# GpSimd without its wait for VectorE's lower part, in a graph layer on one core

## What was changed

The wait of GpSimd for VectorE's low part at the head of each step is taken out. The order of GpSimd's operations stays, and so does every other wait: for ScalarE's scaled products in `fold`, for its high part of x, for its high part of the mix. No other engine's instructions change.

```diff
             for w in range(-1, TILES + 1):
-                if w < TILES and 0 <= burst_at(w) < PAIRS:
-
-                    pool.wait_ge(lo_done, burst_at(w) + 1)
                 if 0 <= w + 1 < TILES:
                     fold(w + 1)
                 if w + 9 < TILES:
```

## The program it belongs to

```python
node = h @ W1                                   # 8192x128 @ 128x16
hw = jnp.einsum('nc,kcf->nkf', h, W2)           # 16 products of 128x128
x = jnp.einsum('nk,nkf->nf', node, hw)          # the mix: 16 scaled terms for each node
x = adj @ x                                     # 8192x8192 @ 8192x128
x = jax.nn.relu(x + node @ b)
out = layernorm(h + x)
```

## The kernel as it stood

| | before |
|---|---|
| median of 3 runs | 915.25 us (914.76 to 915.56) |
| the profiled execution's own time | 914.87 us |
| its span in the profile | 913.1 us |
| TensorE busy | 900.3 us (99%) |
| VectorE busy | 859.4 us (94%) |
| ScalarE busy | 726.4 us (80%) |
| GpSimd busy | 278.5 us (30%) |
| chain that ended last, TensorE's share | 94% |

### One profiled run, no edit

How to read it: one execution, slowest core, us unless ns; L and a number is a source line. 1 busy time by engine, 2 the same in 40 slices (tenths; PEclk the granted TensorE clock), 3 DMA queues, 4 the chain that set the end, 5 groups by cost and what they waited for, 6 DMA issues and landing times.

```text
span 913.1 us, 13053 instructions
## 1 busy us (share of the span) xinstructions
PE 900.3 (99%) x3983; PEld 737.9 (81%) x3983; DVE 859.4 (94%) x1424; ACT 726.4 (80%) x1263; POOL 278.5 (30%) x258
## 2 busy tenths in 40 slices
PE   7999999999999999999999999999999999999997
PEld 4788888888888888888888888888888888888886
DVE  7999999999999999999999999889999999999997
ACT  6788888887877777778777777777788788788785
POOL 5754465464324426244346242222000000000000
PEclk9999999999999999999999999999999999999999
DMA  8067767687877777787877777878999999999992
GB/s 339 24 243 258 290 256 277 260 317 277 322 289 301 295 291 294 289 309 282 296 284 303 285 308 280 319 276 334 392 394 387 411 403 402 402 407 402 407 399 95
DMA packets 44997, 283.05 MB, mean 310 GB/s; under 512 B 4992, under 2 KB 5632, under 8 KB 12160
## 3 DMA queue, kind: packets, MB, share of 16 engines
q1 hardware_dynamic: 42192, 277.96, 78.6%
q10 hardware_dynamic: 2736, 4.26, 1.2%
HBM read 278.00 MB, written 4.19 MB: 309 GB/s over the span
## 4 chain that ended last, share of the span: by engine, by line
PE 94%; DVE 2%; ACT 2%; issue 1%; POOL 1%; DMA 0%; DVEq 0%; ACTq 0%; POOLq 0%
PE bank L816 25%; PE bank L811 25%; PE bank L813 25%; PE bank L776 6%; PE bank L781 6%; PE bank L786 6%; PE bank L868 1%; DVE part L580 1%; PE bank L750 1%; ACT scaled L417 1%; ACT hi_ring L447 0%; PE bank L856 0%; DMA acc_sb<-W 0%; DVE lo_ring L530 0%; DVE parts L548 0%
## 5 line engine op out<-in xcount | busy, mean ns | idle before, releaser
L530 DVE TENSOR_TENSOR lo_ring<-a_ring,hi_ring 128x1024 fp32r<-128x1024 f32 x512 | 611.6, 1234 | 35.1 <-ACT hi_ring L447 34.4
L447 ACT CAST hi_ring<-a_ring 128x1024 fp32r<-128x1024 f32 x511 | 530.0, 1059 | 114.2 <-PE bank L816 113.4
L811 PE MATMUL bank<-hi_ring,mix_lo 128*128 128x512 f32 x1018 | 397.5, 390 | 0.0
L813 PE MATMUL bank<-hi_ring,mix_hi 128*128 128x512 f32 x1018 | 396.2, 389 | 0.0
L816 PE MATMUL bank<-lo_ring,mix_hi 128*128 128x512 f32 x1018 | 313.6, 389 | 0.1
L816 PEld LDWEIGHTS bank<-lo_ring,mix_hi 128*128 128x128 f32 x1018 | 191.0, 188 | 40.5 <-DVE lo_ring L530 0.6
L811 PEld LDWEIGHTS bank<-hi_ring,mix_lo 128*128 128x128 f32 x1018 | 191.1, 188 | 39.2
L813 PEld LDWEIGHTS bank<-hi_ring,mix_hi 128*128 128x128 f32 x1018 | 191.1, 188 | 39.2
L349 POOL TENSOR_TENSOR scaled<-scaled 128x512 f32<-128x512 f32 x64 | 83.4, 1304 | 334.7 <-DVE lo_ring L530 332.8
L417 ACT ACTIVATE scaled<-bank,node 128x128 f32<-128x128 f32 x512 | 146.0, 372 | 25.9 <-POOL folded_sum L354 12.7
L776 PE MATMUL bank<-w_hi,xT_hi 128*128 128x512 f32 x256 | 101.1, 395 | 5.7 <-ACT scaled L417 3.3
(11 more groups left out here) (58 smaller groups left out, 283.6 us busy)
## 6 DMA issues: line engine op xcount, KB each, us to landing
a_ring<-adj SPq DMA_DIRECT2D x256, 1024.0 KB, 5.2
xT<-x_cols SPq DMA_DIRECT2D x16, 256.0 KB, 5.0
x_blk<-x_rows SPq DMA_DIRECT2D x16, 256.0 KB, 5.4
out<-o_sb ACTq DMA_DIRECT2D x15, 256.0 KB, 7.5
acc_sb<-W SPq DMA_DIRECT2D x4, 256.0 KB, 4.1
out<-o_sb ACTq DMA_DIRECT2D x1, 128.0 KB, 1.7
acc_sb<-W ACTq DMA_DIRECT2D x1, 64.0 KB, 3.1
acc_sb<-b ACTq DMA_DIRECT2D x1, 64.0 KB, 3.5
```

The costliest lines, as they stand in the source:

```text
L447: nc.scalar.copy(hi_ring[:, x % RING], a_ring[:, i % AR, 2 * (x % 2):2 * (x % 2) + 2]).then_inc(hi_done, 1)
L530: nc.vector.tensor_tensor(lo_ring[:, x % RING], a_ring[:, i % AR, 2 * (x % 2):2 * (x % 2) + 2], hi_ring[:, x % RING], ALU.subtract).then_i ...
L811: nc.tensor.matmul(sums, mix_lo[:, slot(t + n)], hi_ring[:, s, n], start=(x == first[u] and n == 0), stop=False)
L813: nc.tensor.matmul(sums, mix_hi[:, slot(t + n)], hi_ring[:, s, n], start=False, stop=False)
```

## On the chip

The edit hardly moved the run time (+0.24%).

| | before | after |
|---|---|---|
| median of 10 runs each | 914.71 us (914.41 to 915.58) | 917.32 us (916.85 to 917.56) |
| ratio after to before | | 1.0024, 95% interval 1.0016 to 1.0033 |
| the profiled execution's own time | 914.87 us | 917.0 us |
| its span in the profile | 913.1 us | 915.3 us |
| TensorE busy | 900.3 us | 900.4 us |

The kernel became slower by 0.24%. TensorE does the same work in a span that is 2.1 us longer (915.27 less 913.14 us), and VectorE's sum of busy time is no larger. So the difference is in idle time of TensorE, and has to be found by place.

What follows compares the result with a forecast made beforehand. The prediction took TensorE to bound the kernel where the change acts. It summed 915.25 us less 0 to 0.5 us from the opening, and predicted 915.0 us, between 914.0 and 917.5 us.

Steps and rivals of the forecast that it cites:

- TensorE is the bound, and GpSimd's long wait is off the path: From 200 to 300 us TensorE is busy all 100 us; GpSimd's 332.8 us wait over 54 tiles only idles GpSimd.
- The opening gives at most 0.5 us: In the opening, where TensorE lost 7.3 us, removing the wait saves at most 0.5 us, as it begins near its end.
- The sum would start at most 0.3 us sooner, so that the pattern on VectorE stays nearly as it is: Around 495 us GpSimd's addition, beside the combining, starts at most 0.3 us earlier without the wait; VectorE's pattern stays nearly unchanged.
- The other side: an addition that holds up a low part, at every tile, 948 us: Slower case: additions of 1.31 us hold up VectorE's low parts at every tile, adding 33 us; in part, one in six.

## Afterwards

### Why the prediction was wrong

The main cause: without the wait, GpSimd's addition of 1.3 us starts when ScalarE has scaled the products that it sums. In three places, near 54, 155 and 192 us, that was in front of a low part (a block of the adjacency less its rounded copy) that VectorE had still to do before its combining (adding the other eight products to GpSimd's sum). Each of these low parts took 2.32 us instead of 1.22. VectorE had nothing to spare there, TensorE waited for its combining or its low part, and lost 0.75, 0.9 and 0.45 us. That is 2.1 of the 2.4 us that TensorE lost between its first and its last pair of blocks; the median rose by 2.6 us. With a wait that kept GpSimd a tile ahead but put the addition beside the combining, the time was that of before (ratio 0.9999, 0.999 to 1.0008). With the addition cut to an eighth and no wait, TensorE lost 0.13 us in place of the 2.4.

- **TensorE is the bound, and GpSimd's long wait is off the path.** Right. Taking the wait of 332.8 us away gained nothing, and neither did the 9 us that ScalarE no longer waits for the sums.
- **The opening gives at most 0.5 us.** Right in so far as no gain followed. The first pair came 0.28 us sooner than before, 0.31 sooner with the wait put back at five of its 54 steps, and 0.34 us later with the wait one burst sooner at every step. These distances stood already at GpSimd's ninth addition (40.36 us before; 40.05, 40.04 and 40.68 us), and the wait of before first stopped GpSimd at 43.3 us; so this is variation between executions. It goes with TensorE's clock: TensorE was busy for 7.4 to 7.7 us from 10 to 20 us in all four, and from 20 to 30 us the mean granted clock was 0.83 in the two executions that were later, part of it at 1.2 GHz, and 1.00 (2.4 GHz) in the two that were sooner. The change had lost its lead again by 50.65 us.
- **The sum would start at most 0.3 us sooner, so that the pattern on VectorE stays nearly as it is.** This is the step that failed. It was taken from one burst at 495 us, where the scaling ends at 495.18 and the combining starts at 495.32. It wasn't so everywhere: in the same trace of before, the scaling that a sum needs ended over 1.0 us ahead of the next combining at 13 of the 54 tiles, by up to 1.85 us, most of them where VectorE had fallen behind over its transposes for the node scales (four, 1.34 us together). The wait covered that distance. The distance alone doesn't make a loss: in the three places it was 1.10, 0.62 and 1.00 us, and eight tiles behind 200 us, with 1.63 to 1.85 us, lost nothing. In the three places VectorE had a whole low part still ahead of it when the addition came; at the eight it was already in the last one. The windows said that VectorE was nearer to its limit from 100 to 200 us, busy for 96.2 of 100 us, than from 200 to 300 us with 93.6, and the sample was taken from the easy part.
- **The other side: an addition that holds up a low part, at every tile, 948 us.** The mechanism was the right one, with a chance of one in six, and its size was off: the time measured was 917.32 us. The estimate set a hold-up of 1.31 us at all 54 tiles against VectorE's mean spare time of 0.69 us for a tile. Measured were three low parts held up by 1.1 us and, ahead of two of these, VectorE's sum for the node scales by 1.0 us, and TensorE lost 2.1 us by them. At most of the other tiles the addition either came with the combining or found VectorE in the last low part in front of it, waited (up to 2.3 us long instead of 1.3) and ran beside the combining after all.
- **The range** of 914.0 to 917.5 us held the 917.32 us, but by luck: no term of the sum reaches its upper end. The sum went 0 to 0.5 us to the faster side, and the time rose by 2.6 us; a chance of 0.74 stood on a time within 0.2% of before, and 0.16 on the slower side, where it came out at 0.24%.

GpSimd's addition holds up VectorE in one kind of its instructions and not in another. The low part (two inputs in SBUF) took 2.32 us against the addition instead of 1.22. The first two instructions of a combining (one input from a bank) took 0.61 us with the addition beside them, at 155.74 us with the wait one burst sooner, and 0.61 us with no instruction of GpSimd running, at 56.51 us without a wait. The Trainium skill has the rule, on the page "SBUF — State Buffer", section "Who interferes with whom": a VectorE instruction with two inputs in SBUF contends with a GpSimd instruction that reads SBUF, and one with at most one input in SBUF, outside VectorE's two-port modes, doesn't. The traces here agree with it in these numbers.

### What to carry to other kernels

A wait that makes an engine idle for a third of the time can be there for the other engines: before taking it away, ask what the freed instruction will run beside, at every tile and not at one. The mean spare time of an engine says little about this; the kernel with the wait put back at five of its steps had VectorE busy for 97.5 of 100 us from 100 to 200 us and TensorE lost nothing there, while the change had it at 95.9 and TensorE lost 0.83 us. To start work sooner without the collision, wait for an event of the engine that would be hit (here one burst sooner) instead of for none. Here that cost nothing against before (ratio 0.9999), and gained nothing either.

### What the runs showed of the hardware

A GpSimd instruction that comes while VectorE is in a low part doesn't always get in at that instruction's end. At 52.11 us of the kernel after the low part of the mix took 1.04 us and the next low part of VectorE 1.49 instead of 1.22 us. At 162.02 us the same instruction took 3.32 us while three low parts of VectorE went by unhindered, as VectorE's and GpSimd's timelines of the kernel after show:

```profile
161.53 3.49 DVE L527 TENSOR_TENSOR lo_ring<-a_ring,hi_ring 128x1024 fp32r<-128x1024 f32 x3
...
162.02 3.32 POOL L359 TENSOR_TENSOR mix_lo<-mix_raw,mix_hi 128x128 fp32r<-128x128 f32 x1 [2.00 <-ACT mix_hi L423]
```

What decides this no run here tells.

VectorE's sum of busy time can hide such losses. Here the low parts took 2.4 us more in all (614.0 after, 611.6 before) and the node sums 2.2, but the sums that complete the mix took 4.8 us less (22.7 us, and 27.5 before). Of these 64 sums 30 took over 0.4 us before, each with an instruction of GpSimd beside it, and 10 after.
